# Softmax normalised ahead of the transposes, on GpSimd, in a fused decoder layer

**Trace summary.** One profiled execution on the slowest core, in us unless ns is written; L12 is line 12 of the kernel. 1 busy time (PEld: TensorE's weight loads), 2 busy tenths in 40 slices (PEclk: granted clock), 3 DMA queues, 4 the chain that ended last, 5 costly groups with the idle time before them and its releaser, 6 DMA issues.

```text
span 342.6 us, 5506 instructions
## 1 busy us (share of the span) xinstructions
PE 301.1 (88%) x1978; PEld 256.4 (75%) x1978; DVE 265.4 (77%) x332; ACT 224.5 (66%) x588; POOL 73.0 (21%) x99
## 2 busy tenths in 40 slices
PE   4987797999979979999999899999998998982481
PEld 3746476788868868898989798989887997771450
DVE  0693999976896999987759999868599999868112
ACT  2678966968855769785656887866578879224101
POOL 1375141101010331311104412100034121104101
PEclk9999989999989999999999999999999999998567
DMA  7979006666445143855551537565516293360100
GB/s 247 356 248 324 23 12 218 146 157 152 96 122 124 61 108 56 208 122 125 126 122 61 125 51 194 112 167 123 125 40 145 33 241 67 61 122 0 33 0 31
DMA packets 17707, 41.86 MB, mean 122 GB/s; under 512 B 3208, under 2 KB 8848, under 8 KB 17680
## 3 DMA queue, kind: packets, MB, share of 16 engines
q1 hardware_dynamic: 13648, 26.82, 23.9%
q0 software_dynamic: 4032, 14.68, 23.7%
HBM read 25.64 MB, written 1.18 MB: 78 GB/s over the span
## 4 chain that ended last, share of the span: by engine, by line
PE 43%; DVE 10%; ACT 3%; issue 3%; POOL 3%; ACTq 0%; DVEq 0%; POOLq 0%
PE proj_ps L421 9%; PE o_ps L401 5%; PE s_ps L377 3%; PE pt_ps L389 3%; PE t_ps L487 3%; PE t_ps L469 3%; PE w_ps L300 3%; PE w_ps L302 3%; PE w_ps L301 3%; PE s_ps L365 2%; PE o_ps L402 2%; PE s_ps L408 2%; DVE wqkv_f L849 2%; DVE wqkv_f L841 1%; DVE stats L876 1%
## 5 line engine op out<-in xcount | busy, mean ns | idle before, releaser
L849 DVE TENSOR_TENSOR_SCAN wqkv_f<-wqkv_f 128x1024 f32<-128x1024 f32 x32 | 72.4, 2264 | 0.3
L421 PE MATMUL proj_ps<-wp_f,o_sb 128*128 128x256 f32 x256 | 61.4, 383 | 1.2 <-DVE o_sb L829 1.2
L1073 POOL DMA_DIRECT2D y_sb<-wqkv_f x28 | 24.5, 877 | 169.6 <-DVE wqkv_f L858 123.7
L639 ACT ACTIVATE wqkv_f<-dt,a_mat 128x255 f32<-128x255 f32 x128 | 54.1, 501 | 5.7 <-DVE wqkv_f L1015 2.9
L421 PEld LDWEIGHTS proj_ps<-wp_f,o_sb 128*128 128x128 f32 x256 | 46.7, 193 | 7.0 <-DVE o_sb L829 1.7
L604 ACT ACTIVATE e_sb<-s_ps,negmax 128x128 f32<-128x128 f32 x64 | 22.7, 367 | 34.4 <-DVE negmax L818 34.4
L401 PE MATMUL o_ps<-pt_sb,kv_sb 128*128 128x256 f32 x128 | 39.4, 390 | 4.7 <-ACT pt_sb L618 4.7
L300 PE MATMUL w_ps<-xT_hi,wqkv_hi 128*128 128x256 f16 x150 | 41.2, 275 | 0.6 <-ACT q_sb L587 0.3
L301 PE MATMUL w_ps<-xT_lo,wqkv_hi 128*128 128x256 f16 x150 | 41.2, 275 | 0.0
L302 PE MATMUL w_ps<-xT_hi,wqkv_lo 128*128 128x256 f16 x150 | 41.2, 275 | 0.0
L829 DVE TENSOR_TENSOR o_sb<-o_ps,rz_sb 128x512 f32<-128x512 f32 x32 | 22.0, 687 | 24.5 <-PE o_ps L402 24.2
(11 more groups left out here) (139 smaller groups left out, 557.4 us busy)
## 6 DMA issues: line engine op xcount, KB each, us to landing
y_sb<-wqkv_f POOLq DMA_DIRECT2D x28, 512.0 KB, 6.0
b_row<-bc_rows SPq DMA_DIRECT2D x16, 512.0 KB, 5.8
c_row<-bc_rows SPq DMA_DIRECT2D x16, 512.0 KB, 4.3
wp_f<-in_wpT SPq DMA_DIRECT2D x1, 2048.0 KB, 13.5
wqkv_f<-in_wqkvT SPq DMA_DIRECT2D x1, 1536.0 KB, 8.0
resid<-in_x SPq DMA_DIRECT2D x1, 1024.0 KB, 5.2
out_y<-res SPq DMA_DIRECT2D x4, 256.0 KB, 3.2
wqkv_f<-in_wqkvT SPq DMA_DIRECT2D x1, 768.0 KB, 6.7
```

The source lines that it names most:

```text
L421: m = pe.matmul(proj_ps[:, a * HID:(a + 1) * HID], o_sb[:, h, a * P:(a + 1) * P], wp_f[:, g * QPG + h, :], start=g == h == a == 0, stop=g ...
L639: e = act.activation(decay[:, t % 2, at + 1:at + S], dt[:, j, b * S + 1:(b + 1) * S], ACT.Exp, scale=a_mat[:, j, 2 * m + n:2 * m + n + 1])
L849: dve.tensor_tensor_scan(h_st[:, t % 2, :], decay[:, t % 2, :], drive[:, t % 2, :], 0.0, ALU.mult, ALU.add).then_inc(scan_done, 1)
```

**Timings so far.**

| what | before |
|---|---|
| time, median of 3 runs | 344.59 us (342.47 to 346.37) |
| the profiled execution's own time | 344.44 us |
| span in the profile | 342.6 us, 5506 instructions |
| TensorE matmul busy | 301.1 us, 88% |
| DVE busy | 265.4 us, 77% |
| ACT busy | 224.5 us, 66% |
| POOL busy | 73.0 us, 21% |
| mean granted TensorE clock | 0.96 |
| TensorE busy from 150 to 168 and from 168 to 187 us | 18.00 and 19.00 us |
| ACT's copy of the spread reciprocals (L624) | 16 times, median 1024 ns |
| TensorE waits for the reciprocals, all steps | 2.2 us, 2 times |

**Reference program.**

```python
scores = jnp.einsum('bsgqd,btgd->bgqst', q, k) * scale
scores = jnp.where(causal, scores, jnp.finfo(scores.dtype).min)
attn = jax.nn.softmax(scores, axis=-1)
out = jnp.einsum('bgqst,btgd->bsgqd', attn, v)
out = out.reshape(b, s, NH * D)
return jnp.einsum('bse,he->bsh', out, weight_proj)
...
x = _layernorm(x + _L0_attn_ref(x, L0_attn_weight_qkv, L0_attn_weight_proj), axis=-1)
```

**Change tried.** The exponentials of a group are multiplied in place, row by row, by the reciprocal of their sum on POOL, in eight operations (128 and 256 columns for each of four heads), once DVE has made the reciprocals. The transposes wait for these operations. The spreading of the reciprocals (TensorE), its copy (ACT) and its buffer go, and DVE copies O from PSUM instead of multiplying it. In POOL's list the scaling stands after the step's first accumulating DMA, and ahead of the norms that stand at place "a"; that of group 0 stands ahead of the conversion of the later tokens.

```diff
@@ -197,7 +195,7 @@
         first_full, first_free = sem("first_full"), sem("first_free")
         w_full, w_free = sem("w_full"), sem("w_free")
         scores_ready, max_done, exp_done = sem("scores_ready"), sem("max_done"), sem("exp_done")
-        rsum_done, rz_ready, rz_out = sem("rsum_done"), sem("rz_ready"), sem("rz_out")
+        rsum_done, e_scaled = sem("rsum_done"), sem("e_scaled")
         pt_ready, pt_out, pv_done, o_done = sem("pt_ready"), sem("pt_out"), sem("pv_done"), sem("o_done")
         proj_done, proj_added = sem("proj_done"), sem("proj_added")
 
@@ -367,8 +365,6 @@
                 m.then_inc(scores_ready, 1)
 
             def scores_bottom(i, pair):
-                if i and pair == 0:
-                    pe.wait_ge(rz_out, i)
                 o = s_bot[pair]
                 pe.matmul(o[:, :, P:S], ident_b[:], mask_b[:].unsqueeze(1).broadcast_to((P, 2, P)),
                           start=True, stop=False, skip_group_check=True)
@@ -380,7 +376,7 @@
 
             def transposes(i, h):
                 k = QPG * i + h
-                pe.wait_ge(exp_done, k + 1)
+                pe.wait_ge(e_scaled, 2 * k + 2)
                 if k:
                     pe.wait_ge(pt_out, k)
                 else:
@@ -401,12 +397,6 @@
                 pe.matmul(o, kv_sb[:, i % 3, S:S + D], p_t[:, 0:S], start=True, stop=False, skip_group_check=True)
                 pe.matmul(o[:, P:S], kv_sb[:, i % 3, S + D:S + 2 * D], p_t[:, S:S + P], start=False, stop=True,
                           skip_group_check=True).then_inc(pv_done, 1)
-
-            def inverse_sums(i):
-                pe.wait_ge(rsum_done, i + 1)
-                for k in range(2 * QPG):
-                    m = pe.transpose(rz_ps[:, k * P:(k + 1) * P], rsum[:, i % 2, k:k + 1].broadcast_to((P, P)), ident[:])
-                m.then_inc(rz_ready, 1)
 
             def project(i, pair):
                 b, g = divmod(i, NKV)
@@ -557,8 +547,6 @@
                     qkv_unit(s + 1, 2)
                 if j >= 0:
                     transposes(j, 3)
-                if i < NG:
-                    inverse_sums(i)
                 phases(tail_at(PE_TAIL, s, "b"))
                 if j >= 0:
                     pv(j, 2)
@@ -616,12 +604,6 @@
                 if k >= 2:
                     act.wait_ge(pv_done, k - 1)
                 act.activation(pt_sb[:, h % 2, :], pt_ps[:, 0:3 * P], ACT.Copy).then_inc(pt_out, 1)
-
-            def rz_copy(i):
-                act.wait_ge(rz_ready, i + 1)
-                if i >= 2:
-                    act.wait_ge(o_done, 2 * (i - 1))
-                act.activation(rz_sb[:, i % 2, :], rz_ps, ACT.Copy).then_inc(rz_out, 1)
 
             def scan_decay(t):
                 b, m = divmod(t, TPB)
@@ -786,8 +768,6 @@
                     kv_copy(s + 1)
                 if j >= 0:
                     pt_copy(j, 3)
-                if i < NG:
-                    rz_copy(i)
                 phases(tail_at(ACT_TAIL, s, "b"))
             phases(ACT_LAST)
 
@@ -821,13 +801,11 @@
                 dve.wait_ge(exp_done, QPG * (i + 1))
                 dve.reciprocal(rsum[:, i % 2, :], esum[:, i % 2, :]).then_inc(rsum_done, 1)
 
-            def normalise_out(i, pair):
+            def copy_out(i, pair):
                 dve.wait_ge(pv_done, QPG * i + 2 * pair + 2)
-                dve.wait_ge(rz_out, i + 1)
                 if i:
                     dve.wait_ge(proj_done, 2 * (i - 1) + pair + 1)
-                dve.tensor_tensor(o_sb[:, 2 * pair:2 * pair + 2, :].rearrange("p h s -> p (h s)"), o_ps,
-                                  rz_sb[:, i % 2, pair * 512:(pair + 1) * 512], ALU.mult).then_inc(o_done, 1)
+                dve.tensor_copy(o_sb[:, 2 * pair:2 * pair + 2, :].rearrange("p h s -> p (h s)"), o_ps).then_inc(o_done, 1)
 
             def four(ap):
                 return ap.rearrange("p (n j l) -> p n j l", n=2, j=DT)
@@ -1024,7 +1002,7 @@
                 if s > 1:
                     drive_in(t1)
                 if j >= 0:
-                    normalise_out(j, 0)
+                    copy_out(j, 0)
                 if i < NG:
                     invert_sums(i)
                 if s == 5:
@@ -1034,14 +1012,14 @@
                     drive_in(t0)
                     scan(t0)
                     times_c(t0)
-                    normalise_out(j, 1)
+                    copy_out(j, 1)
                     drive_in(t1)
                 if s:
                     scan(t1)
                     times_c(t1)
                 phases(tail_at(DVE_TAIL, s, "b"))
                 if j >= 1:
-                    normalise_out(j, 1)
+                    copy_out(j, 1)
             phases(DVE_LAST)
 
         @block.gpsimd
@@ -1072,6 +1050,14 @@
                 y = y_sb[:, b % 2, :, :, :].rearrange("p n j l -> p (n j l)")
                 pool.dma_start(y, h_st[:, t % 2, :], accum_op=ALU.add).then_inc(acc_done, 16)
 
+            def scale_rows(i):
+                pool.wait_ge(rsum_done, i + 1)
+                for h in range(QPG):
+                    for n, cols in enumerate((slice(0, P), slice(P, 3 * P))):
+                        e = e_sb[:, i % 2, h, cols]
+                        pool.tensor_scalar(e, e, rsum[:, i % 2, 2 * h + n:2 * h + n + 1], 1.0, ALU.mult,
+                                           ALU.mult).then_inc(e_scaled, 1)
+
             def norm_scale(n, b):
                 two = slice(2 * b, 2 * b + 2)
                 pool.wait_ge(mv_done[n], 2 * b + 2)
@@ -1093,10 +1079,11 @@
                     pool.wait_ge(q01_loaded, 16)
                     pool.wait_ge(wq_loaded[0], 16)
                 wq_high(g)
+            pool.wait_ge(a_exp, 1)
+            pool.tensor_scalar(a_mat[:], a_mat[:], -1.0, 1.0, ALU.mult, ALU.mult).then_inc(a_done, 1)
+            scale_rows(0)
             pool.wait_ge(x_rest_loaded, 16)
             pool.tensor_scalar(xT_hi[:, :, S:], xT_f[:, :, S:], 1.0, 1.0, ALU.mult, ALU.mult).then_inc(x_rest_hi, 1)
-            pool.wait_ge(a_exp, 1)
-            pool.tensor_scalar(a_mat[:], a_mat[:], -1.0, 1.0, ALU.mult, ALU.mult).then_inc(a_done, 1)
             pool.wait_ge(x_rest_hi, 1)
             for k in range(KT):
                 pool.tensor_tensor(xT_lo[:, k, S:], xT_f[:, k, S:], xT_hi[:, k, S:], ALU.subtract).then_inc(x_rest_lo, 1)
@@ -1113,6 +1100,8 @@
                     skip(1)
                 if s:
                     accumulate(2 * s - 2)
+                if 0 < s < NG:
+                    scale_rows(s)
                 phases(tail_at(POOL_TAIL, s, "a"))
                 if s:
                     accumulate(2 * s - 1)
```

More of the change, by code:

```diff
@@ L102, in decoder_kernel @@
         pt_sb = sb("pt_sb", [P, 2, 3 * P])
-        rz_sb = sb("rz_sb", [P, 2, QPG * S])
         o_sb = sb("o_sb", [P, QPG, S])
@@ L171, in decoder_kernel @@
         s_bot = [s_ps[:, 1 + n, :].rearrange("p (h t) -> p h t", h=2) for n in range(2)]
-        rz_ps = s_ps[:, 1:3, :].rearrange("p c n -> p (c n)")
         in_ps = [pt_ps, t_ps, o_ps, proj_ps]
```

**Predicted.** The prediction took TensorE to set the pace mid-kernel, with first norms on POOL delaying steps 5, 9 and 13. It summed 344.6 - 11.5 + 20 = 353 us, range 343 to 361.

**Outcome.** The kernel now needs 9.5% more time.

The changed kernel takes 375.46 us (median of 5 runs, 373.27 to 376.29), the kernel before 343.28 us beside it (5 runs, 340.32 to 346.37). The ratio is 1.095, 95% interval 1.090 to 1.099: slower by 32 us, where 353 was forecast. The times of the experiments are medians of all their executions and the ratios leave out slow ones, of which there is one of four with the first norms ahead (353.5 us, the profiled one), one of four with TensorE kept busy and three of ten with the second norms moved too; without them the medians are 347.1, 366.0 and 339.5 us.

A forecast was written before the change was run, and what follows sets the result against it.

The forecast's parts named there:

- 11.5 us saved on TensorE: 13 steps without a norm on POOL at 0.87 us plus 2.2 us of waits make 13.5 us; 11.5 counted.
- 20 us lost to the first layer norms of steps 5, 9 and 13: First norms queue behind the scaling on POOL: 7.6 us delay less 0.87 saved, 6.7 a step, 20 in three.
- TensorE sets the pace: Mid-kernel, between 150 and 187 us, TensorE is busy in all 37 us while DVE and ACT wait for it.
- without the eight transposes 0.87 us a step come off it: In each of 16 steps eight transposes leave TensorE, and the next matmul could start 0.87 us sooner.
- DVE's copy in place of the product: On DVE, the 0.69 us product becomes a copy, taken to be as long.
- POOL's eight scalings of a step are held up by DVE and take 6 us: Behind each reciprocal on POOL: 3 us a step undisturbed, about 6 beside DVE's scan and product by C.
- a delay of the norm passes in full in steps 5, 9 and 13: ACT and TensorE already wait there, so the first norm's delay of 1.6 + 6 = 7.6 us passes in full.
- the norm's later start: The first norm's scale, begun at 184.35, queues behind scaling that can't begin before 186.08; 1.6 us counted.
- in most steps POOL had the time: In most steps POOL has about 6 us for scaling, as the transposes come 9 us after the reciprocal.
- The rival that was named: POOL isn't held up much: scaling 3 us, three delays make 11 against 13.5 saved, 342 us; no separate chance given.

**Why the direction was right and the size wrong.**

The forecast was 353 us, with a range of 343 to 361: it added up 11.5 us saved on TensorE and 20 us lost to the first layer norms of steps 5, 9 and 13.

**The main cause.** The change costs 32 us (343.3 to 375.5) because, in POOL's ordered list, the scaling stands ahead of the layer norms. The norm's statistics lie ready while POOL waits for the reciprocals of the sums and then scales for 6 to 10 us. ACT waits for the norm, and behind that ACT instruction stand the copies of K, V and of the last transposes that TensorE needs. With the same operations and only the first norm of steps 5, 9 and 13 moved ahead of the scaling, the kernel took 349.2 us: 26 to 28 us of the 32 were gone. With the second norm of steps 6, 10 and 14 moved ahead of half the scaling as well it took 339.9 us, 1.5% faster than the kernel before (interval 1.0 to 2.0%). Without any scaling it took 338.9, 1.2% faster (0.5 to 2.0%). So the scaling itself, some 100 us of busy time on POOL, costs nothing that these runs resolve, and they would resolve some 3 us; its place in the queue is what cost the time.

**That TensorE sets the pace, and that without the eight transposes 0.87 us a step come off it.** Half true, and the first wrong term. 11.5 us were forecast; with the scaling left out the saving measured 4.3 us (338.9 against 343.2). In the profile seven of the fifteen intervals between reciprocals (3, 8, 9, 11, 12, 13 and 15) were 0.55 to 0.88 us shorter, and that up to step 5 by 2.5, but those up to steps 1, 2, 4, 6 and 10 stayed within 0.1 us, and that up to step 7 was 0.25 us shorter. DVE's copy in place of the product took 687 ns, as long as before. In step 13, which has a first norm, TensorE's earlier arrival only lengthened its wait for ACT's copy, 1.92 us in place of 1.04, and behind that wait the granted clock fell (0.73 and 0.70 in the two stretches of 3 us), so that the interval to step 14 grew by 1.65 us. The wrong step was the one that let a saving of the busiest engine count in nearly every step, without looking at each for a wait to follow it.

**That POOL's eight scalings of a step are held up by DVE and take 6 us.** Right: 6.06 to 6.09 us in every step from 2 on but step 5. In step 0, where DVE was idle behind the reciprocals, the same eight operations took 3.25 us. In step 9 the first two are the long ones:

```profile
194.86 2.23 POOL L1058 TENSOR_SCALAR e_sb<-e_sb,rsum 128x128 f32<-128x128 f32 x1 [11.62 <-DVE rsum L802]
197.07 1.45 POOL L1058 TENSOR_SCALAR e_sb<-e_sb,rsum 128x256 f32<-128x256 f32 x1
198.50 2.45 POOL L1058 TENSOR_SCALAR e_sb<-e_sb,rsum 128x128 f32<-128x128 f32 x6
```

They end at 197.08 and 198.52, just behind DVE's scan (196.91) and product by C (198.17). In the other direction little shows: the median scan took 2,278 ns before and after, and the product by B 1,216 ns; its longest, beside the scaling in step 1, took 1,461 ns, where the longest before took 1,392. The Trainium skill ("GPSIMD Engine Reference", section "Key points") says that POOL shares its SBUF interfaces with VectorE and contends with DVE instructions that have two SBUF inputs; by that, these traces agree, with 3.25 against 6.07 us. It failed in size in step 5: there the scan is preceded by three more DVE operations on SBUF (1.31, 1.24 and 1.38 us) and the scaling took 10.18 us.

**That a delay of the norm passes in full in steps 5, 9 and 13.** Right in steps 9 and 13. 6.7 us a step were forecast, with 1.6 us for the norm's later start, which is 1.73 by the same rows (186.08 - 184.35). In step 9 the distance from the reciprocals to the last P V matmul (the product of the transposed exponentials with V) grew from 6.47 to 13.00 us, so by 6.5, in step 13 from 6.47 to 13.01. In step 5, with its longer scaling, it grew from 5.80 to 16.24, by 10.4: 3.7 us more than forecast. Not all of that reached the next step: with the clock held up by idle transposes, the intervals from these three steps to the next were 8.7, 6.5 and 6.5 us longer than before, 21.8 in all for the forecast 20.

**What was not in the sum: the clock.** The forecast put nothing for it. TensorE stood still for 8.46 us in step 9, and the matmuls behind it ran at a granted clock of 0.50 of 2.4 GHz, thus 1.2 GHz, for 4 us, where the kernel before had 1.00. Eight score matmuls took 1.91 us for 1.05, and the stretch up to the next transposes 6.18 for 3.81, 2.4 us more. 6.5 and 2.4 are the 8.9 us by which this interval grew. With idle transposes filling the waits, and the P V matmul of step 9 again 13.00 us behind the reciprocals, the clock stayed at 1.00 there and the kernel took 368.2 us instead of 375.5: 7 to 9 us of the 32 are the clock that fell, 6.7 of them in the intervals behind steps 5, 9 and 13 (1.6, 2.4 and 2.7). The Trainium skill ("TensorE: Matmul & The Clock Gate", section "Part 1: The HAM clock gate") names 1.2 GHz as the rate behind an idle phase and 2.4 GHz that of a busy engine; by that, the rows at 0.50 and 1.00 agree.

**What was also not in the sum: the second norm.** The forecast looked at the first norm's place alone, counted steps 6, 10 and 14 among those without a norm on POOL, and said that in most steps POOL had the time. In these three steps the second norm waits too. Its shift made ACT wait 10.2 us in all instead of 2.4, and the intervals behind grew by 4.6 us in the profile. The time between the kernel with only the first norms moved and that with the second moved too is larger, 349.2 to 339.9 us; the ratios to the kernel before are 1.014 and 0.985, with intervals that leave 1.5 to 4.4% for it, thus 5 to 15 us. The three intervals behind the second norms account for 6.4 us (16.74 - 14.84, 16.75 - 14.83, 16.57 - 14.00), which lies within that; whether there is more, and what it is, stays open.

**The sum again.** Term by term and about, the forecast of 353 us missed 7.2 us of saving that did not come (11.5 against 4.3), 6.7 us of clock, 4.6 us of second norms and 1.8 us of first norms, and began 1.3 us too high (344.6 for 343.3): 372 us. The 3.5 us to the measured 375.5 are not accounted for; the profiled execution itself took 373.3. So the direction came out by the mechanism that was forecast, and the size was wrong mainly by one term that was too large, the saving, and two that were put at nothing, the clock and the second norms. The rival that was named, scaling of only 3 us and thus 342 us, was excluded by the 6.07 us.

**What to carry to other kernels.**

Before work is put on an engine that is mostly idle, read its list in order: whatever stands behind the new work also waits for the new work's input, and a few 2-element operations that another engine waits for must stand ahead of it. Here the order alone was worth some 36 us (375.5 to 339.9). A saving on the busiest engine counts only in steps where no wait takes it back, and a wait that is added costs its length and then, here, the slower clock behind it: 2.4 us behind a wait of 8.5 us, 1.6 us behind one of 13.4.

**What the runs showed of the hardware.**

- TensorE behind a wait of 8.46 us had a granted clock of 0.50 for 4.0 us; behind one of 1.92 us, in the kernel without scaling, the matmuls began at their usual length (0.70 us for two) and slowed soon after (1.91 us for eight, granted clock 0.73 and 0.70). Behind the 2.08 us of step 5 before, none was slow (1.05 us for eight). So in these traces a wait of 2 us cost the clock once and once not.
- A scaling on POOL that meets a DVE scan or product of two SBUF tiles ends just behind it: the first one of step 9 took 2.23 us and ended 0.17 us after the scan, where the same operation took 0.37 us beside an idle DVE. Eight scalings took 3.25 us beside an idle DVE, 6.07 us beside a scan and a product, 11.09 us in step 1, where DVE worked on without a break. DVE's own medians didn't change.
- 240 idle transposes in the waits of steps 5, 9 and 13 made the kernel 7.2 us faster (375.5 to 368.2).
